# Adding onto copied banks: tokens, residual and attention row placed in PSUM by ScalarE before the products

## The diff under test

Before, a product with a row of ones (`row_ones`, `row_parts`) added the attention's row to each attention product, VectorE added the tokens to the feed-forward products (`z_rows`), and it added the attention to the rest in an operation of its own (`add_attention`). After, ScalarE copies the normalised tokens (`begin_ffn`) and the residual with the row (`begin_attention`) into the banks, and the products add on top of them; VectorE adds the row to the residual (`add_row`). The attention's banks are other ones. On every engine the order of the calls is changed as well.

```diff
-        ps_attn = [bank[2 + p % 2] for p in range(PAIRS)]
-        ps_attn_end = bank[5]
+        ps_attn = [bank[6 - p % 2] for p in range(PAIRS)]
+        ps_attn_end = bank[0]
...
+            def begin_ffn(p):
+                if p < 2:
+                    act.wait_ge(xn_even_ready, PAIRS - 1)
+                    act.wait_ge(xn_odd_ready, PAIRS + 1)
+                    act.wait_ge(masked, max(n for n, h in enumerate(ps_h) if h is ps_ffn[p]) + 1)
+                else:
+                    act.wait_ge(z_ready, p - 1)
+                nc.scalar.activation(halves(ps_ffn[p]), xn[:, pair(p), 0:D], ACT.Copy).then_inc(ffn_begun, 1)
+            def begin_attention(p):
+                if p < 2:
+                    act.wait_ge(masked, max(n for n, h in enumerate(ps_h) if h is ps_attn[p]) + 1)
+                else:
+                    act.wait_ge(out_ready, p - 1)
+                act.wait_ge(x_row_ready, p + 1)
+                if p < PAIRS - 1:
+                    nc.scalar.activation(halves(ps_attn[p]), x_sb[:, pair(p), :], ACT.Copy).then_inc(attn_begun, 1)
+                else:
+                    nc.scalar.activation(attn_half(p, 0), x_sb[:, 2 * p, :], ACT.Copy).then_inc(attn_begun, 1)
+                    act.wait_ge(z_ready, PAIRS - 1)
+                    nc.scalar.activation(attn_half(p, 1), x_sb[:, 2 * p + 1, :], ACT.Copy).then_inc(attn_begun, 1)
...
 # VectorE
             def attention_row():
-                link(nc.vector.tensor_tensor(attn_row[:, :], ps_row[0:ROW_PARTS, 0:D], row_bias[:, :], ALU.add))
-                link(nc.vector.tensor_copy(row_parts[:, :], attn_row[:, :]))
-                nc.vector.tensor_tensor(row_parts[32:33, :], attn_row[32:33, :], row_parts[32:33, :].bitcast(F32),
-                                        ALU.subtract).then_inc(attn_row_ready, 1)
+                nc.vector.tensor_tensor(attn_row[:, :], ps_row[:, 0:D], row_bias[:, :],
+                                        ALU.add).then_inc(attn_row_ready, 1)
+            def add_row(p):
+                nc.vector.tensor_tensor(x_sb[:, pair(p), :], x_sb[:, pair(p), :],
+                                        attn_row[:, :].rearrange("p (o d) -> p o d", o=1).to_broadcast([P, 2, D]),
+                                        ALU.add).then_inc(x_row_ready, 1)
             def z_rows(p):
                 dve.wait_ge(ffn_ready, p + 1)
-                nc.vector.tensor_tensor(z[:, p % 2, :, :], halves(ps_ffn[p]), xn[:, pair(p), 0:D],
-                                        ALU.add).then_inc(z_ready, 1)
                 for t in range(2):
-                    last = nc.vector.bn_stats(z_stats[:, 2 * p + t, :], z[:, p % 2, t, :])
+                    last = nc.vector.bn_stats(z_stats[:, 2 * p + t, :], ps_ffn[p][:, D * t:D * (t + 1)])
...
-            def add_attention(p):
-                nc.vector.tensor_tensor(out_sb[:, pair(p), :], halves(ps_attn[p]), x_sb[:, pair(p), :],
-                                        ALU.add).then_inc(out_ready, 1)
+            def combine_half(p, t):
+                dve.wait_ge(z_ready, p + 1)
+                dve.wait_ge(z_rstd_ready, p + 1)
+                dve.wait_ge(attn_ready, 2 * p + t + 1 if p == PAIRS - 1 else 2 * (p + 1))
+                return nc.vector.scalar_tensor_tensor(out_sb[:, 2 * p + t, :], z[:, p % 2, t, :],
+                                                      z_rstd[:, 2 * p + t:2 * p + t + 1], attn_half(p, t),
+                                                      ALU.mult, ALU.add)
...
 # VectorE, order
-            w2_last_low()
...
             mask(5)
             mask(6)
             mask(7)
             head_variance()
+            mask(8)
+            w2_last_low()
+            group_norm()
             path_rows(1)
-            group_norm()
-            mask(8)
             mask(9)
             z_rows(0)
             attention_row()
+            add_row(0)
             z_moments(0)
             matrix_low()
             z_rows(1)
+            combine(0)
             z_moments(1)
-            combine(0)
-            combine(1)
-            add_attention(0)
+            add_row(1)
+            add_row(2)
             z_rows(2)
             z_moments(2)
+            add_row(3)
+            z_rows(3)
+            combine(1)
+            z_moments(3)
             combine(2)
-            z_rows(3)
-            add_attention(1)
-            z_moments(3)
-            add_attention(2)
-            combine(3)
-            add_attention_half(3, 0)
-            add_attention_half(3, 1)
+            combine_end(0)
+            combine_end(1)
...
 # TensorE
             def ffn(p, t):
...
-                    if p < 2:
-                        pe.wait_ge(masked, max(n for n, h in enumerate(ps_h) if h is ps_ffn[p]) + 1)
-                    else:
-                        pe.wait_ge(z_ready, p - 1)
+                    pe.wait_ge(ffn_begun, p + 1)
...
             def attention(p, t):
-                mm(ps, row_ones[:, :], row_parts[:, :], start=False, stop=True)\
+                pe.wait_ge(attn_begun, p + t + 1 if p == PAIRS - 1 else p + 1)
...
 # TensorE, order
             hidden_split(7)
+            hidden_split(8)
             route(1)
-            hidden_split(8)
             maps()
             head_spread()
             hidden_split(9)
             ffn(0, 0)
             ffn(0, 1)
             output_row()
+            output_map()
             ffn(1, 0)
-            output_map()
             ffn(1, 1)
...
 # GpSimd, order
             hidden_low(6)
+            z_pow(0)
             hidden_low(7)
-            z_pow(0)
```

More of the change, by code:

```diff
@@ L23 @@
 SPLIT_ROWS = 65
-ROW_PARTS = 65
 WARM = 19
@@ L38, in columns @@
     late = places([("feature_rank", NJ), ("rank", E), ("bo2", E), ("wo2", E),
-                   ("part_rows", 1), ("rows", 2 * D), ("b2", D), ("head_mask", P), ("head_mean", P), ("beta", D), ("out_b", D),
+                   ("rows", 2 * D), ("b2", D), ("head_mask", P), ("head_mean", P), ("beta", D), ("out_b", D),
                    ("gamma", D)])
@@ L90, in block_kernel @@
         ident_bf = sb("ident_bf", [P, P], BF16)
-        row_bias = sb("row_bias", [ROW_PARTS, D])
+        row_bias = sb("row_bias", [P, D])
         minus_half = sb("minus_half", [P, 1])
@@ L101, in block_kernel @@
             part(early_sb, early_at, n) for n in ("ident", "bq", "gnw", "gnb", "tap", "b1", "bo1")]
-        feature_rank, rank, bo2, wo2, part_rows, rows, b2, head_mask, head_mean, beta, out_b, gamma = [
+        feature_rank, rank, bo2, wo2, rows, b2, head_mask, head_mean, beta, out_b, gamma = [
             part(late_sb, late_at, n) for n in (
-                "feature_rank", "rank", "bo2", "wo2", "part_rows", "rows", "b2", "head_mask",
+                "feature_rank", "rank", "bo2", "wo2", "rows", "b2", "head_mask",
                 "head_mean", "beta", "out_b", "gamma")]
@@ L171, in block_kernel @@
         attn_lo = sb("attn_lo", [P, DC, D], F32R)
-        attn_row = sb("attn_row", [ROW_PARTS, D])
-        row_parts = sb("row_parts", [ROW_PARTS, D], F32R)
-        row_ones = sb("row_ones", [ROW_PARTS, P], F32R)
+        attn_row = sb("attn_row", [P, D])
         bank = [ctx.enter_context(nc.psum_tensor(f"ps_bank{i}", [P, 512], F32)) for i in range(8)]
@@ L210, in block_kernel @@
              "center_ready", "xm_ready", "prep_ready")]
+        ffn_begun, attn_begun, x_row_ready = [sem(n) for n in ("ffn_begun", "attn_begun", "x_row_ready")]
         (xm_hi_ready, xm_lo_ready, w1_hi_ready, w1_lo_ready, w2_hi_ready, w2_lo_ready, w2_last_ready, path_bias_ready,
@@ L486, in _ @@
             center(2, 1, 2)
+            token_rows()
             attention_high(0)
             router(0)
+            gram_lower()
             mixed_high(0)
-            token_rows()
+            bias(0)
+            bias(1)
             mixed_high(1)
[L492 to L496, removed]
             bias(2)
             bias(3)
+            choices(0)
+            w2_high()
             copy_queries_values()
             hidden_high(0)
-            attention_high(1)
[L502 to L506, removed]
+            query_products()
+            router(1)
+            hidden_high(1)
+            hidden_high(2)
+            bias(4)
+            attention_high(1)
             bias(5)
             bias(6)
+            hidden_high(3)
             choices(1)
-            hidden_high(3)
             hidden_high(4)
@@ L513, in _ @@
             bias(8)
-            bias(9)
+            begin_ffn(0)
+            begin_ffn(1)
             hidden_high(5)
             hidden_high(6)
+            turned_map()
+            bias(9)
             hidden_high(7)
             hidden_high(8)
-            turned_map()
             hidden_high(9)
+            begin_attention(0)
             output_matrix()
+            begin_ffn(2)
+            begin_ffn(3)
+            begin_attention(1)
+            begin_attention(2)
+            begin_attention(3)
         @block.vector
@@ L579, in row_biases @@
```

(108 more changed lines are left out.)

## What the kernel has to compute

```python
xn = layernorm(x)                                  # no gain, no bias
qkv = xn @ Wqkv.T + bqkv                           # 32 heads of 8
ctx = (q k^T) v                                    # linear attention: no softmax
ctx = groupnorm_per_head(ctx) * gn_w + gn_b
attention = ctx @ out_w.T + out_b

xm = tap[0] * xn[s-1] + tap[1] * xn[s] + tap[2] * xn[s+1]
h = xm @ W1[path] + b1[path]                       # 9 paths, 64 features each
path = argmax(tanh(xm @ Wo1 + bo1) @ Wo2 + bo2)    # one path for each token
ffn = layernorm(xn + (h[path] @ W2[path] + b2[path])) * gamma + beta
out = x + attention + ffn
```

## Where the time went without the edit

| | before |
|---|---|
| time, median of 3 runs | 70.25 us (70.17 to 70.4) |
| the profiled execution's own time | 70.09 us |
| its span in the profile, slowest core | 68.3 us (cores 67.5 to 68.3) |
| PE busy | 63.4 us, 93% of the span |
| DVE busy | 54.1 us, 79% |
| ACT busy | 32.9 us, 48% |
| POOL busy | 27.2 us, 40% |
| share of the chain that ended last: PE, DVE, DMA, POOL | 76%, 6%, 6%, 4% |

### Its profile

One profiled execution on the slowest core, in us unless ns is written; L12 is line 12 of the kernel. 1 busy time (PEld: TensorE's weight loads), 2 busy tenths in 40 slices (PEclk: granted clock), 3 DMA queues, 4 the chain that ended last, 5 costly groups with the idle time before them and its releaser, 6 DMA issues.

```text
span 68.3 us, 1175 instructions; the slowest of 8 cores (67.5 to 68.3 us)
## 1 busy us (share of the span) xinstructions
PE 63.4 (93%) x388; PEld 52.7 (77%) x388; DVE 54.1 (79%) x162; ACT 32.9 (48%) x58; POOL 27.2 (40%) x33
## 2 busy tenths in 40 slices
PE   3999998999999999999999999999999999999900
PEld 1333686898889874599889787999999999999900
DVE  4437886998999939966777998689967999899960
ACT  0430399769769599696991493995030000000000
POOL 3104779900000039216392079299399400500400
PEclk9999999999999999999999999999999999999999
DMA  0495599999920000000000000000000002200444
GB/s 0 133 317 202 70 365 410 270 293 297 279 107 3 0 0 10 0 0 0 0 5 0 0 0 10 0 0 0 0 0 0 0 10 73 81 5 0 154 163 145
DMA packets 3014, 5.80 MB, mean 85 GB/s; under 512 B 432, under 2 KB 2480, under 8 KB 2880
## 3 DMA queue, kind: packets, MB, share of 16 engines
q1 hardware_dynamic: 2400, 5.13, 24.0%
q10 hardware_dynamic: 576, 0.52, 2.2%
q0 software_dynamic: 32, 0.07, 0.3%
HBM read 4.68 MB, written 1.05 MB: 84 GB/s over the span
## 4 chain that ended last, share of the span: by engine, by line
PE 76%; DVE 6%; DMA 6%; POOL 4%; issue 3%; DVEq 1%; POOLq 0%
PE ps_bank L921 24%; PE ps_bank L997 13%; DMA x_sb<-x 6%; PE ps_bank L1093 5%; PE ps_bank L978 4%; PE ps_bank L958 4%; PE ps_bank L981 3%; PE ps_bank L984 3%; PE ps_bank L928 3%; PE ps_bank L1011 2%; DVE x_stats L538 2%; POOL x_rstd L284 2%; POOL xn L292 2%; PE ps_bank L946 2%; PE ps_bank L1041 1%
## 5 line engine op out<-in xcount | busy, mean ns | idle before, releaser
L306 POOL TENSOR_TENSOR hm_lo<-hm,hm_hi 128x512 fp32r<-128x512 f32 (+1 forms) x10 | 12.7, 1284 | 9.5 <-ACT hm_hi L419 9.4
L997 PE MATMUL ps_bank<-xm,w_sb 128*128 128x256 f32 x40 | 9.6, 381 | 0.0
L921 PE MATMUL ps_bank<-w_hi,hm_hi 128*128 128x256 f32 x32 | 9.4, 295 | 0.0
L921 PE MATMUL ps_bank<-w_hi,hm_lo 128*128 128x256 f32 x32 | 9.0, 280 | 0.0
L921 PE MATMUL ps_bank<-w_lo,hm_hi 128*128 128x256 f32 x32 | 9.0, 280 | 0.0
L1162 PE MATMUL ps_bank<-warm 128*128 128x512 bf16 x19 | 6.9, 548 | 1.2 <-DVE warm L809 1.2
L631 DVE SCALAR_TENSOR_TENSOR hm<-chosen,late_sb,ps_bank 128x512 f32<-128x512 bf16 (+1 forms) x10 | 7.0, 741 | 1.3 <-ACT chosen L387 1.1
L997 PEld LDWEIGHTS ps_bank<-xm,w_sb 128*128 128x128 f32 x40 | 7.2, 190 | 0.8
L321 POOL TENSOR_TENSOR z_rstd<-z_var,minus_half 128x2 f32<-128x2 f32 x4 | 3.4, 856 | 9.8 <-DVE z_var L777 9.8
L311 POOL TENSOR_TENSOR w_lo<-w_sb,w_hi 128x256 fp32r<-128x256 f32 x4 | 2.8, 726 | 11.3 <-ACT w_last L407 11.3
L394 ACT ACTIVATE ps_bank<-ps_bank,early_sb 128x512 f32<-128x512 f32 (+1 forms) x10 | 6.2, 654 | 1.2 <-PE ps_bank L984 1.2
(11 more groups left out here) (141 smaller groups left out, 148.5 us busy)
## 6 DMA issues: line engine op xcount, KB each, us to landing
w_sb<-w SPq DMA_DIRECT2D x2, 640.0 KB, 8.4
attn_w_sb<-attn_w SPq DMA_DIRECT2D x1, 1280.0 KB, 7.7
late_sb<-late SPq DMA_DIRECT2D x1, 896.0 KB, 10.4
out<-x_sb SPq DMA_DIRECT2D x3, 256.0 KB, 2.2
x_sb<-x ACTq DMA_DIRECT2D x4, 128.0 KB, 4.7
x_sb<-x SPq DMA_DIRECT2D x4, 128.0 KB, 4.5
out<-x_sb SPq DMA_DIRECT2D x2, 128.0 KB, 1.8
early_sb<-early POOLq DMA_DIRECT2D x1, 73.0 KB, 4.5
```

The lines of the kernel that those rows point to most:

```text
L306: nc.gpsimd.tensor_tensor(hm_lo[g][0:r, j, :], hm[0:r, j, :], hm_hi[g][0:r, j, :].bitcast(F32), ALU.subtract).then_inc(hm_lo_ready, 1)
L921: last = mm(ps, a, r, start=(i == 0 and not started), stop=(i == len(todo) - 1 and ended))
L997: last = mm(ps_h[n][:, toks], w1_sb[:, c, chunk(j)], xm[:, c, GT * g + PT * first:GT * g + PT * (first + pairs)], start=(c == 0), stop=(c ...
```

## A guess before measuring

TensorE was taken to set the pace from about 12 to 64 us. Late start 1.9 plus low parts 0.1 minus savings 0.7 gives 1.3 us, so 70.25 becomes about 71.5 us, between 70.5 and 72.3 us.

## Measured

Change in run time: +1.4%.

| | before | after |
|---|---|---|
| time, undisturbed runs | 70.17 to 70.4 us | 71.12 to 71.63 us |
| ratio to before | | 1.0145, 95% interval 1.0101 to 1.0189 |
| the profiled execution's own time | 70.09 us | 71.18 us |
| its span, slowest core (core 7 in both) | 68.3 us | 69.4 us |
| PE busy | 63.4 us | 63.1 us |

What follows compares the result with a forecast made beforehand.

Steps and rivals of the forecast that it cites:

- The chain from the route to the first feed-forward product: Ahead of the first feed-forward product: late route, masks, mask(8) and low part start it at 44.35 instead of 42.42 us, 1.9 lost.
- The way out that the forecast allowed for: First half: new order brings masks forward or starts TensorE earlier, gap almost gone, 69.6 us; chance of faster 0.17.
- The low part as the last gate: VectorE's low part of the last W2 block, 0.42 us behind mask(8), is what the first feed-forward product waits for.
- The copy of the tokens is off the path: ScalarE's copy of the tokens, behind mask(7), is done before the first feed-forward product's wait ends; no time added.
- What the change takes away: TensorE's row products ahead of the last feed-forward products, 0.26 us, and VectorE's tail, 0.45 us: together about 0.7 us gained.
- the wait for the bank of the last pair: Near the end: pair 1's combine, which frees pair 3's bank, comes after the last statistics; one reason the tail counts only 0.45 us.
- The 0.1 us for the low parts of group 1: Third feed-forward pair: group 1's low parts, behind the first power, end about when it wants them; 0.1 us added.
- the late start: The first feed-forward product starts at about 44.35 instead of 42.42 us: 1.9 us lost.
- the gain at the end: VectorE's tail loses the token sum, 0.68 us, and the last adds, 0.76 us; counted as 0.45 us gained.

## Looking back

### Why the prediction was right

The forecast was 71.5 us, a kernel that is slower by 1.3 us; measured were 71.12 to 71.63 us (median 71.19) and 1.0 us (ratio 1.0145, 1.0101 to 1.0189). The main cause of the loss is the new order of two calls, by which the first feed-forward product starts 1.68 us later: route(1), which spreads the paths chosen by the second half of the tokens, now stands behind hidden block 8 on TensorE, and the low part of the last W2 block behind mask(8) on VectorE. With the route put back, the low part made early and everything else of the change kept, the ratio to the kernel before is 0.996 (0.9935 to 0.9986); with the route alone put back it is 1.0012 (0.998 to 1.0043), with the low part alone made early 1.0114 (1.0078 to 1.0149). The copies by ScalarE, the substance of the change, aren't the cause: with them in place and these two calls moved, TensorE has no wait left at the first product.

- **The chain from the route to the first feed-forward product** was the step that carried the forecast, and it held. Forecast: the paths copied at 39.96 us, masks to 43.0, mask(8) to 43.8, low part to 44.25, first product at 44.35 us against a start of 42.42 before, 1.9 us lost. Measured: 39.75, 42.44, 43.16, 43.61, 43.97 us, 1.68 us lost against 42.29 (the first row of the product itself). It was over-sized by 0.25 us, mainly since TensorE ended the route at 39.71 us where 39.93 was put in, and three masks took 2.06 instead of 2.27 us; a longer pause between the low part and the product (next point) took part of that back. The way out that the forecast allowed for, a new order of the first half that brings all of this forward, came to no more than those 0.2 us.
- **The low part as the last gate** was right, though the trace of the changed kernel names the second copy. With the low part made early and nothing else, the first product started at 43.20 instead of 43.97 us, while the second copy ended at 43.78. Between the end of the low part and the product 0.36 us pass in the changed kernel, where 0.1 was put in; two more waits stand behind that one in TensorE's order, and what they cost wasn't measured. The Trainium skill, in "Perfetto Trace Analysis", section "Identifying Dependency Chains", says that an instruction that waits on several engines may have further wait instructions in front of it; that fits the way in which the trace picked the wrong releaser here, but no run shows these waits one by one.
- **The copy of the tokens is off the path**: right. With the route put back and the low part made early, TensorE has no wait at the first product, which starts at 42.14 us, and block 9 none either.
- **What the change takes away**, 0.26 us of row products ahead of the last feed-forward product and 0.45 us at the end: 0.21 us less from the first to the end of the last feed-forward product and 0.67 us less from there to VectorE's last sum were measured. The end gained more than was put in: the token sum and the separate adds are out of VectorE's last stretch, and the wait for the bank of the last pair cost TensorE only 0.2 us.
- **The 0.1 us for the low parts of group 1** didn't appear in the changed kernel: the third feed-forward pair started without a wait. It is a limit that shows as soon as the first product comes earlier: with the low part made early, that pair started when GpSimd had done its last low part, and 0.77 us won became 0.42. With the route put back as well, about 0.25 us were lost there.
- **The stores were left out of the sum.** From VectorE's last sum to the end of the span it took 2.58 us instead of 2.28 on core 7. The last store but two is issued 0.42 us ahead of the last two instead of 1.25 us (rows below), and the last two landed in 2.3 us instead of 1.8 (median). In the three runs of the changed kernel with calls moved, which keep the 0.42 us, the last two took 2.2 to 2.4 us; in the kernel before with the route moved, which keeps 1.25 us, they took 1.8. That the closer issue is the reason is likely from these rows, and no run changed it alone.

The queue's timeline (SyncE) of the kernel before, core 7, and then of the kernel after, core 7:

```profile
64.47 0.37 SPq L273 DMA_DIRECT2D out<-x_sb  x1
65.72 0.82 SPq L276 DMA_DIRECT2D out<-x_sb  x2
```

```profile
65.93 0.37 SPq L271 DMA_DIRECT2D out<-x_sb  x1
66.35 0.96 SPq L274 DMA_DIRECT2D out<-x_sb  x2
```

So the mechanism was right, and that the sum came within 0.3 us of the measured loss is in part luck: the late start was over-sized by 0.25 us, 0.1 us for the low parts did not come, the gain at the end was under-sized by 0.22 us, and against these stand 0.3 us of the stores that were missing.

### What to carry to other kernels

When a change also moves calls in an engine's order, cost the moves by themselves: follow the moved call to what it feeds, and see what the bottleneck engine waits for last. Here two moved calls cost more than the change gained, and moving one of them back, the route, won nearly all of the loss back. Where several waits end together, the trace's releaser is a guess; take one of them away and see whether the wait shrinks.

### What the runs showed of the hardware that had not been expected

**Two engines on one door.** In the kernel before, VectorE's two operations that scale the output weights (128x256, SBUF to SBUF) take 0.35 us each, in a stretch where GpSimd has nothing to do. With route(1) moved behind hidden block 8 in that kernel, they fell together with three subtractions on GpSimd (44.76 to 48.50 us); the first took 0.35 us, the second 3.87, and ended at 48.65 us. It was the same on all eight cores (3.88 us on core 0, 3.86 on core 2). GpSimd lost nothing: its three took 3.74 us, and 3.79 us in the kernel before, where VectorE's two operations were over ahead of them. The line's own view in that run (durations min/median/max in ns, first and last start in us):

```profile
L739 DVE TENSOR_SCALAR outw_scaled<-attn_w_sb,gn_scale x2: 354/2112/3870, 44.5 to 44.8; 128x256 f32<-128x256 f32 x2
```

The Trainium skill, in "SBUF — State Buffer", section "SBUF: two separate sides", says that VectorE in some of its modes and GpSimd take a shared pair of ports exclusively, for a whole instruction, and the loser blocks. The trace agrees in its times, and adds that the loser stood behind three instructions of GpSimd in a row (to 48.50 us), not one. Whether VectorE was in such a mode the trace doesn't show, and no run moved the two apart with all else kept, so the reason is argued.

**The clock after a pause.** In the same run TensorE stood still for 2.02 us on core 5, with the granted clock at 1.00 until then. After it, the granted clock was about half, the lower level of 1.2 GHz, for some 3 us. The windows view of core 5 (stretch, its length, busy time and instructions of PE, PEld, DVE, ACT and POOL, then granted clock, DMA share, GB/s):

```profile
47.00:49.00 2.00, 0.03 (x1) 0.03 (x1) 1.97 (x4) 0.00 (x0) 1.50 (x2) 1.00 0.00 0
49.00:51.00 2.00, 2.00 (x6) 1.34 (x7) 1.97 (x4) 1.36 (x3) 0.00 (x0) 0.51 0.00 0
51.00:53.00 2.00, 2.00 (x13) 2.00 (x13) 1.90 (x7) 0.28 (x1) 0.00 (x0) 0.64 0.00 0
53.00:55.00 2.00, 2.00 (x13) 1.79 (x12) 0.97 (x4) 0.00 (x0) 1.69 (x2) 1.00 0.00 0
```

Six of the eight cores show the fall in this execution; cores 0 and 2, with a like pause (2.1 us on core 0), stayed at 1.00 and have spans of 71.6 and 71.5 us instead of 72.8 to 73.3. In the changed kernel, whose longest pause in that stretch is 1.14 us, the clock stayed at full speed there.
